# Dense experts of a mixture layer: the down product with its operands exchanged, and a transposition behind it

**Profile.** How to read it: one execution, slowest core, us unless ns; L and a number is a source line. 1 busy time by engine, 2 the same in 40 slices (tenths; PEclk the granted TensorE clock), 3 DMA queues, 4 the chain that set the end, 5 groups by cost and what they waited for, 6 DMA issues and landing times. The chain is left out here.

```text
span 1243.2 us, 30130 instructions
## 1 busy us (share of the span) xinstructions
PE 1044.6 (84%) x12354; PEld 783.1 (63%) x12354; DVE 754.1 (61%) x1475; ACT 552.4 (44%) x994; POOL 448.2 (36%) x496
## 2 busy tenths in 40 slices
PE   5899999997566479999999859998789967699992
PEld 4788888885445357777777626665336634467871
DVE  2455555552775448888888567886568868541222
ACT  2455555553223236666666515554345524343120
POOL 1223223222347324444444342220514256327143
PEclk9999999999898569999999959998799959879997
DMA  7300000000000010000000000000395210511334
GB/s 238 123 1 1 1 1 1 1 1 1 1 1 1 3 35 2 3 3 3 3 2 3 2 1 2 2 2 2 111 376 143 52 36 3 139 46 59 87 98 122
DMA packets 38115, 53.23 MB, mean 43 GB/s; under 512 B 3182, under 2 KB 29428, under 8 KB 37588
## 3 DMA queue, kind: packets, MB, share of 16 engines
q1 hardware_dynamic: 35996, 47.05, 12.3%
q0 software_dynamic: 1984, 4.26, 1.0%
HBM read 29.15 MB, written 22.16 MB: 41 GB/s over the span
## 5 line engine op out<-in xcount | busy, mean ns | idle before, releaser
L1372 ACT COPY e_PT<-probsT 128x512 f32<-128x512 f32 x128 | 68.9, 589 | 87.7 <-PE probsT L1309 87.7
L495 POOL TENSOR_TENSOR c_P<-c_P,c_rl 128x1024 f32<-128x1024 f32 x32 | 60.7, 1896 | 129.5 <-DVE c_rl L624 129.5
L1439 DVE TENSOR_REDUCE e_mx<-scores 128x16 f32<-128x1024 f32 x64 | 78.4, 1225 | 33.9 <-PE scores L1297 32.7
L621 DVE TENSOR_REDUCE c_rl<-c_P 128x8 f32<-128x1024 f32 x32 | 39.0, 1220 | 81.9 <-ACT c_P L329 81.9
L1218 POOL TENSOR_TENSOR e_RK<-e_Ks,W 128x512 f32<-128x512 f32 x64 | 65.9, 1040 | 55.2 <-PE scores L1297 28.3
L521 PEld LDWEIGHTS misc<-c_xs,c_AQ 128*128 128x128 f32 x488 | 62.2, 193 | 35.0 <-issue 33.5
L1309 PE MATMUL probsT<-W,e_P 128*128 128x128 f32 x512 | 70.0, 280 | 15.6 <-ACT e_P L1379 15.6
L1442 DVE TENSOR_TENSOR e_P<-scores,e_mx 128x1024 f32<-128x1024 f32 x64 | 78.4, 1225 | 6.5
L1323 PEld LDWEIGHTS mixed<-e_Vbd,e_PT 128*64 128x64 f32 x2048 | 64.9, 138 | 26.5 <-issue 17.7
L1323 PE MATMUL mixed<-e_Vbd,e_PT 128*64 128x18 f32 x2048 | 71.3, 212 | 1.8 <-DVE e_o L1467 1.4
L545 PE MATMUL mixed<-c_PT,c_cs 128*128 128x512 f32 x128 | 68.0, 613 | 4.5 <-ACT c_RT L595 3.1
(11 more groups left out here) (354 smaller groups left out, 2487.4 us busy)
## 6 DMA issues: line engine op xcount, KB each, us to landing
hbm_dist<-u_Z SPq DMA_DIRECT2D x16, 768.0 KB, 7.7
u_S<-hbm_dist SPq DMA_DIRECT2D x64, 128.0 KB, 2.9
e_w<-in_w SPq DMA_DIRECT2D x12, 256.0 KB, 2.8
W<-in_wpack SPq DMA_DIRECT2D x1, 2489.0 KB, 13.0
hbm_slots<-r_blank SPq DMA_DIRECT2D x6, 350.0 KB, 6.1
e_xin<-hbm_slots SPq DMA_DIRECT2D x6, 350.0 KB, 3.4
W<-in_wpack SPq DMA_DIRECT2D x1, 2048.0 KB, 8.7
hbm_results<-r_blank SPq DMA_DIRECT2D x1, 2048.0 KB, 11.5
```

The costliest lines, as they stand in the source:

```text
L495: pool.tensor_tensor(pr, pr, bc(rl[:, a.up, :].unsqueeze(2), [P, PAIRS, KEYS]), ALU.mult).then_inc(s["scaled"], 1)
L1372: act.copy(PT[:, n % 2, half * 512:(half + 1) * 512], K.psT[:, half * 512:(half + 1) * 512]).then_inc(s["tcopied"], 1)
L1439: dve.tensor_reduce(top, sc, AX.X, ALU.max).then_inc(s["maxed"], 1)
```

**Old kernel.**

| | before |
|---|---|
| time, median of 3 runs | 1248.19 us (1245.63 to 1248.31) |
| the profiled execution's own time | 1245.02 us |
| its span | 1243.2 us |
| TensorE busy in the span | 1044.6 us (84%) |
| ScalarE, VectorE busy in the span | 552.4 us, 754.1 us |
| TensorE busy, 1117 to 1161 us | 44.00 us of 44 |
| ScalarE, VectorE busy, 1117 to 1161 us | 10.85 us, 8.88 us |
| granted TensorE clock, 1117 to 1161 us | 1.00 |

**Reference program.**

```python
probs = softmax(x @ router_weight)                  # x: [2048, 128], 8 experts
top_p, top_i = top_k(probs, 2); top_p = top_p / sum(top_p)
# every expert takes its tokens in order, up to cap = 640 of them
act = gelu(einsum('ech,ehf->ecf', exp_in, moe_w1))  # 128 -> 512
exp_out = einsum('ecf,efh->ech', act, moe_w2)       # 512 -> 128
out = hidden_after_attn + scatter_add(exp_out * top_p)
```

**Patch.** The down product of a unit takes the weights as the stationary operand and the 512 tokens as the moving one, and so comes out with features in rows (four products, summed over the four blocks of hidden features, in place of sixteen). ScalarE copies this to a new tile yT in SBUF; TensorE transposes its four blocks of 128x128 into another PSUM bank (misc), from where VectorE weighs them. The transposes of unit u stand behind the up product of unit u+4 in TensorE's program, where there is one. ScalarE's copy of unit u stands ahead of its Gelu of unit u+4.

```diff
-            dT = sb("dT", [P, 4, FC, 512])
+            dT, yT = sb("dT", [P, 4, FC, 512]), sb("yT", [D, 2, 512])
...
-                        wait(dve, s["dyout"], u - 3)
...
-                            last = dve.scalar_tensor_tensor(K.X[:, t, :], down_bank(u)[:, i * D:(i + 1) * D],
+                            last = dve.scalar_tensor_tensor(K.X[:, t, :], K.psM[:, i * D:(i + 1) * D],
...
-                    for u in range(UNITS):
-                        wait(act, s["dy"], u - 3)
+                    def dense_gelu(u):
+                        if u >= UNITS:
+                            return
+                        wait(act, s["dyT"], u - 3)
                         for f in range(FC):
                             act.wait_ge(s["dh"], FC * u + f + 1)
                             act.activation(dT[:, u % 4, f, :], up_bank(f), ACT.Gelu).then_inc(s["dgelu"], 1)
+
+                    for u in range(4):
+                        dense_gelu(u)
+                    for u in range(UNITS):
+                        act.wait_ge(s["dyT"], u + 1)
+                        wait(act, s["dy"], u - 1)
+                        act.copy(yT[:, u % 2, :], down_bank(u)).then_inc(s["dyTout"], 1)
+                        dense_gelu(u + 4)
...
                     def dense_down(u):
                         e, g = divmod(u, 4)
                         pe.wait_ge(s["dgelu"], FC * (u + 1))
-                        wait(pe, s["dyout"], u - 1)
+                        wait(pe, s["dyTout"], u - 1)
+                        for f in range(FC):
+                            last = pe.matmul(down_bank(u), M.w2[:, e, f, :], dT[:, u % 4, f, :], start=(f == 0),
+                                             stop=(f == FC - 1))
+                        last.then_inc(s["dyT"], 1)
+
+                    def dense_turn(u):
+                        pe.wait_ge(s["dyTout"], u + 1)
+                        wait(pe, s["dyout"], u)
                         for i in range(4):
-                            for f in range(FC):
-                                last = pe.matmul(down_bank(u)[:, i * D:(i + 1) * D], dT[:, u % 4, f, i * P:(i + 1) * P],
-                                                 M.w2[:, e, f, :], start=(f == 0), stop=(f == FC - 1))
+                            last = pe.transpose(K.psM[:, i * D:(i + 1) * D], yT[:, u % 2, i * P:(i + 1) * P], K.ident)
                         last.then_inc(s["dy"], 1)
...
                         dense_down(u)
                         dense_up(u + 4)
+                        dense_turn(u)
```

More of the change, by code:

```diff
@@ L2414, in stage_moe @@
         with ExitStack() as st:
-            s = K.sems(st, "e7_", "chain shifted exped counted summed placed scattered dh dgelu dy dyout xin0 xin1 w1in0 "
+            s = K.sems(st, "e7_", "chain shifted exped counted summed placed scattered dh dgelu dyT dyTout dy dyout xin0 xin1 w1in0 "
                                   "w1in1 w2in0 w2in1 turned xT h gelu y yout back0 back1 back2 back3 loaded0 loaded1 loaded2 loaded3 added stored")
```

**Forecast.** TensorE was taken to set the time where the change acts: 2.5 us more TensorE work plus 3.6 us of waits for the copy in the last four units, 6.1 us on 1248.2, gave 1254 us, range 1250 to 1258.

**Outcome.** New time over old: 1.005, so close to no change.

| | before | after |
|---|---|---|
| time, median of 42 runs | 1247.66 us | 1254.82 us |
| ratio, with 95% interval | 1 | 1.005 (1.0039 to 1.0062) |
| span of the profiled execution | 1243.2 us | 1253.7 us |
| TensorE busy | 1044.6 us | 1054.3 us |
| ScalarE busy | 552.4 us | 556.4 us |

The kernel became slower by 0.5%, or 6.2 us of 1247.66 by the ratio (4.9 to 7.7); the two medians themselves are 7.2 us apart.

What follows compares the result with a forecast made beforehand.

Steps and rivals of the forecast that it cites:

- three terms: Dense experts: 0.13 us a unit saved by fewer weight loads, about 0.44 us a unit of transposes added, 3.6 us of waits.
- The product itself hardly gets shorter: Dense down product: a 512-column pass costs 0.43 us, as much as four 128-column passes; only 0.13 us a unit saved.
- The transposes are TensorE's own time: Dense experts on TensorE: four added transposes a unit, about 0.44 us, all on the chain of waits.
- The copy is hidden in four units and waited for in four: ScalarE's copy: hidden by the next up product in the first four units; 0.9 us wait in each last one, 3.6 us.
- TensorE's drain: Last four units: TensorE waits for its own product to drain before the copy, 0.16 us each.
- a first weight load: Last four units, when TensorE starts again after the copy: by estimate 0.1 us each.
- the way to an end that is not slower: Last units' wait hides behind slack, transposes overlap the stream: 1247 us; chance 0.10 within 0.2%, 0.03 faster by more.
- TensorE's unbroken chain: Dense experts: the chain of waits is TensorE's alone, 3.57 us down and 3.44 us up products following without a gap.

**Why the prediction was right.**

The kernel came out 0.5% slower (1254.82 us, ratio 1.005), and the main cause is that the change adds 6.0 us to a stretch in which TensorE alone set the time before: from the first dense down product to the first sparse product that needs the dense result, 44.08 us became 50.05. The transposes add 3.5 us, TensorE's wait for ScalarE's copy in the last four units adds 3.5, and the exchanged product saves 1.0. The forecast of 1254 us was the sum of three terms, and each is seen in the trace. That the time itself, 1254.82 us, came within 1 us is in part luck: the medians of the two kernels are 7.2 us apart, their ratio gives 6.2 with 4.9 to 7.7, and 6.1 had been forecast.

- **The product itself hardly gets shorter.** The step: a pass over 512 columns costs as much as four over 128, because weights were loaded behind the stream already. Measured 3.44 us a unit against 3.57, and 8 x 0.13 = 1.0 us saved in all. The Trainium skill, Perfetto Trace Analysis, section Optimizing Tensor Performance, says that larger products are more efficient than smaller ones where they are possible; the trace agrees in direction, by 4% of this product and no more.
- **The transposes are TensorE's own time.** The step: four of them, 0.44 us a unit, from the five of the sparse rows at 0.55. Measured 0.44 us where they follow another product; 8 x 0.44 = 3.5 us. With products exchanged and transposes made, but of a tile that needed no copy, the stage was 46.48 us, 2.40 above before; 3.5 - 1.0 = 2.5 had been reckoned.
- **The copy is hidden in four units and waited for in four.** The step: an up product of 3.44 us covers the copy of units 0 to 3; the last four have none, and wait 0.9 us each. Measured 1.31 us from the end of the product to the end of the transposes, where 0.44 would do: 0.87 us, four times 3.5. Copy (0.59) and restart (0.04) came as reckoned; TensorE's drain and a first weight load, put at 0.16 and 0.1, are seen only together, as 0.24; no row shows the 0.1 by itself. Without the copy the stage was 3.57 us shorter than after the change. With the transposes of three of these units moved behind the next product, all work kept, it was 1.73 us shorter; more would have come back, but for two groups of transposes that then meet in one PSUM bank, the second held until VectorE had read the first (1.14 us of reading, of which 0.93 us lengthened the stretch).

One step, named as the way to an end that is not slower, did not hold in its size: that with wait and transposes hidden the 0.13 us a unit would remain as a gain, 1247 us from 1248.2. With the exchange alone the time was 1246.37 us against 1246.0 for the kernel before, timed beside it (ratio 0.9999, 0.9974 to 1.0024), and TensorE stood 1.4 us for the first sparse rows, which come by GpSimd's scatters and a load of 3.27 us. Before the change those rows were there only some 0.2 us before TensorE came to them (an estimate: from the issue of the load to TensorE's use of the rows 3.63 us passed before, and 3.41 us where TensorE waited), and about 0.9 us of the wait are a slower last scatter in that profile. The prediction took TensorE's unbroken chain for the only one. It changed nothing in the forecast, since a slower TensorE moves away from it: after the change the transposes that need those rows start without a wait.

The difference of the two profiled spans, 10.5 us, would have misled: 4.3 us of it lie ahead of the changed stretch, in code that is the same. In five profiles with that same code the stretch starts anywhere from 1117.5 us (mean granted clock of the span 0.914) to 1126.1 (0.907), and the kernel before by itself ran from 1241.49 us at 0.916 to 1256.08 at 0.905. That the 4.3 us are no part of the change follows from the ratio: with the 6.0 they would make 10.3 us, where it allows 7.7 at most.

**What to carry to other kernels.**

Before widening the moving operand, compare the time per column of the narrow and the wide products in the same trace: where they are within a few per cent, fewer instructions give next to nothing (4% of the product here), and a transposition with a copy in front is pure cost. A copy between two TensorE steps is free only while other TensorE work stands between them in program order; look at the last turns of the loop, where that work runs out. And an unbroken chain on one engine does not say how far behind the next chain is: find the nearest transfer that it has to meet before counting on a gain.

**What the runs showed of the hardware that was not expected.**

The landing of the same transfer was not constant: from the start of the last scatter to the issue of the load that waits for it, 2.30 us passed before and 2.29 after the change, but 3.19 with the exchange alone and 3.90 with three units' transposes moved. Only with the exchange alone, where TensorE had no slack, did this become a wait of TensorE. The granted clock of TensorE stayed at 1.00, the upper of its two levels, through the stage after the change, in spite of four waits of 0.68 us: the windows view (us, busy and instructions of each engine, granted clock, share and rate of DMA) over the first units and over the last ones in two parts:

```profile
core 0: us, PE busy (x) PEld busy (x) DVE busy (x) ACT busy (x) POOL busy (x), PEclk, DMA share, GB/s
1123.00:1155.00 32.00, 32.00 (x87) 14.70 (x85) 4.50 (x16) 12.02 (x21) 24.10 (x26) 1.00 0.17 57
1155.00:1166.00 11.00, 8.97 (x31) 4.31 (x31) 2.25 (x8) 1.75 (x3) 0.95 (x1) 1.00 0.28 78
1166.00:1172.50 6.50, 5.73 (x22) 2.80 (x19) 3.24 (x11) 0.64 (x2) 0.00 (x0) 1.00 0.21 55
```
